# Four-layer graph network: normalized x transposed by block swaps in SBUF and VectorE, floored x1 less its mean on ScalarE

### Which function is being tuned?

```python
h = relu(LN(x));  x = x + L0(h, adj)   # relu(mask * (D^-1/2 (adj + I) D^-1/2 (h W^T + b)))
h = relu(LN(x));  x = x + L1(h, adj)   # softplus(LN(h)g+b @ W_self + (I - A_norm) @ LN(h)g+b @ W_neigh)
h = relu(LN(x));  x = x + L2(h, adj)   # A_norm @ (h W) + b
h = relu(LN(x));  x = x + L3(h)        # 1x1 conv, 17-tap conv, message passing with exp(-dist), GRU gates
return x
```

### What was edited?

`xh0` is now floored as it is made, has two buffers, and its 32x32 blocks are swapped by 16 DMAs from SBUF to SBUF into `h0b`; one VectorE transpose inside the blocks gives `h0t`. The four TensorE transposes and the PSUM eviction are gone. `cc` is `Relu(x1 + nm1)` on ScalarE, `nm1` being the negated mean from a small VectorE operation. The order of instructions within the steps is new on all five queues; the loads of the weights are issued one place later in the fill, and the raw weights share their memory with tiles that are used later. Small start-up semaphores are merged.

```diff
 # SyncE
-                if k == -3:
-                    load(0, 0)
+                p, q = s % 2, (s + 1) % 2
+                if on[-2]:
+                    sp.wait_ge(S["x4_done"], k - 2)
+                    sp.dma_start(out_g[k - 3], x4[:, q]).then_inc(x_stored[q], 16)
+                if on[4]:
+                    wait(sp, S["deg_done"], k + 2)
+                    sp.dma_start(adj_in[:, q], adj_g[k + 3]).then_inc(adj_loaded[q], 16)
+                if k == -2:
                     load_first()
                     load_constants()
-                if -3 <= k < NG - 4:
-                    load(k + 4, s % 2)
-                if k == -3:
+                if k == -1:
                     load_weights()
+                if on[4]:
+                    wait(sp, S["x1_done"], k + 2)
+                    sp.dma_start(x_in[:, q], x_g[k + 3]).then_inc(x_loaded[q], 16)
+                if on[3]:
+                    sp.wait_ge(S["xh0_done"], k + 3)
+                    wait(sp, S["h0t_done"], k + 1)
+                    swap_blocks(h0b[:, p], xh0[:, p], h0b_loaded[p])
+                if on[4]:
+                    wait(sp, S["adj_t_done"], k + 2)
+                    ... adj_b blocks of k + 3
+            def swap_blocks(dst, src, sem):
+                for b in range(BLOCKS):
+                    for c in range(BLOCKS):
+                        sp.dma_start(dst[c * BLOCK:(c + 1) * BLOCK, :, b * BLOCK:(b + 1) * BLOCK],
+                                     src[b * BLOCK:(b + 1) * BLOCK, :, c * BLOCK:(c + 1) * BLOCK]).then_inc(sem, 16)
 # ScalarE
-                    scaled(xh0, x_in[:, p], r0d, nm0, S["xh0_done"])
-                    act.wait_ge(S["h0t_psum"], k + 3)
-                    nc.scalar.activation(h0t[:], XA[:], ACT.Relu).then_inc(S["h0t_done"], 1)
+                    if k + 4 > 2:
+                        act.wait_ge(h0b_loaded[q], (u + p + 1) * 16 * BLOCKS * BLOCKS)
+                    scaled(xh0[:, q], x_in[:, q], r0d, nm0, S["xh0_done"], ACT.Relu)
+                    act.wait_ge(S["nm1_done"], k + 3)
+                    for g in range(G):
+                        last = nc.scalar.activation(cc[:, g], x1[:, g], ACT.Relu, bias=nm1[:, g:g + 1])
+                    last.then_inc(S["c_done"], 1)
 # VectorE
-                    for g in range(G):
-                        last = nc.vector.tensor_scalar(cc[:, g], x1[:, g], mv1[:, g, 0:1], mv1[:, g, 0:1], ALU.max, ALU.subtract)
-                    last.then_inc(S["c_done"], 1)
+                    nc.vector.tensor_scalar(nm1[:], mv1[:, :, 0], -1.0, None, ALU.mult).then_inc(S["nm1_done"], 1)
+                    dve.wait_ge(h0b_loaded[p], (u + 2) * 16 * BLOCKS * BLOCKS)
+                    nc.vector.transpose(h0t[:], h0b[:, p]).then_inc(S["h0t_done"], 1)
 # TensorE
-                    pe.wait_ge(S["xh0_done"], k + 4)
-                    transposes(XA, xh0).then_inc(S["h0t_psum"], 1)
```

More of the change, by code:

```diff
@@ L198, in graph_net @@
         xc_lo = sb("xc_lo", [P, G, P], f32r)
+        with nc.sbuf_tensor("w_raw", [P, N_SPLIT, P], f32) as w_raw:
+            pass
         ge = sb("ge", [P, 2, GP])
@@ L280, in graph_net, with wait @@
         x_stored = (S["x_stored_0"], S["x_stored_1"])
-        def wait(eng, sem, n):
+        h0b_loaded = S["h0b_loaded_0"], S["h0b_loaded_1"]
+        def wait(eng, sem, n, each=1):
             if n > 0:
-                eng.wait_ge(sem, min(n, NG))
+                eng.wait_ge(sem, each * min(n, NG))
         def steps(eng, body):
             def peeled(k):
-                body(k, k // 2, k % 4, {ahead: 1 <= k + ahead <= NG for ahead in range(-3, 6)})
-            for k in range(-4, NG + 4):
+                body(k, k // 2, k % 4, {ahead: 1 <= k + ahead <= NG for ahead in range(-8, 6)})
+            for k in range(-4, NG + 9):
                 peeled(k)
@@ L408, in body @@
                     nc.gpsimd.tensor_tensor(he[:], parity(ht[:, p], 0), pe_sb[:, 0], ALU.add).then_inc(S["he_done"], 1)
+                if on[2]:
+                    if k < 2:
+                        wait(pool, S["loads_consts"], N_CONSTS * 16)
+                    pool.wait_ge(S["x2_done"], k + 2)
+                    nc.gpsimd.tensor_tensor(x2b[:], x2[:], b2_bc[:].unsqueeze(1).broadcast_to([P, G, P]),
+                                            ALU.add).then_inc(S["x2b_done"], 1)
+                if on[3]:
+                    pool.wait_ge(S["pin1_done"], k + 3)
+                    nc.gpsimd.tensor_tensor(q1[:], pin1[:], neg_half[:, 0:G], ALU.pow).then_inc(S["q1_done"], 1)
                 if on[2]:
@@ new lines, in body @@
+                if on[1]:
+                    act.wait_ge(S["mp_done"], k + 1)
+                    nc.scalar.activation(msg[:], mp[:, :, 0:P], ACT.Relu).then_inc(S["msg_done"], 1)
+                if on[3]:
+                    act.wait_ge(S["nmq_done"], k + 3)
+                    scaled(z1, cc, q1, nmq, S["z1_done"])
+                if on[1]:
+                    act.wait_ge(S["dist_done"], k + 1)
+                    nc.scalar.activation(XB, XB, ACT.Exp, scale=2.0).then_inc(S["ex_done"], 1)
@@ new lines, in body @@
+                if on[0]:
+                    act.wait_ge(S["nl_done"], k)
+                    nc.scalar.activation(nq[:], ne[:], ACT.Exp, scale=-1.0).then_inc(S["nq_done"], 1)
+                if on[3]:
+                    if k < 2:
+                        act.wait_ge(S["loads_consts"], N_CONSTS * 16)
+                    act.wait_ge(S["z1t_psum"], k + 3)
+                    nc.scalar.activation(z1t[:], XA[:], ACT.Identity, bias=vec[:, 1:2], scale=vec[:, 0:1]).then_inc(S["z1t_done"], 1)
+                if on[4]:
+                    if k < 2:
+                        act.wait_ge(S["loads_first"], N_FIRST * 16)
+                    act.wait_ge(S["rsd_done"], k + 4)
+                    for g in range(G):
+                        last = nc.scalar.activation(bb[:, g], b0_bc[:], ACT.Copy, scale=rsd[:, g:g + 1])
+                    last.then_inc(S["bb_done"], 1)
@@ new lines, in body @@
+                if on[2]:
+                    act.wait_ge(S["nm3_done"], k + 2)
+                    scaled(xh3, x3[:, (s + 1) % 4], rs3, nm3, S["xh3_done"])
+                if on[1]:
+                    act.wait_ge(S["a3_done"], k + 1)
+                    nc.scalar.activation(xn_hi[:], GI[:], ACT.Copy).then_inc(S["xn_hi_done"], 1)
+                if on[3]:
+                    act.wait_ge(S["w1_done"], k + 3)
+                    nc.scalar.activation(self1[:], GH[:], ACT.Copy).then_inc(S["self1_done"], 1)
@@ L642, in body @@
-                if on[2]:
-                    dve.wait_ge(S["adj_t_done"], k + 2)
-                    wait(dve, S["crs_done"], k + 1)
-                    nc.vector.tensor_reduce(cin[:, 0:4], adj_t[:, (s + 1) % 4], AX.X, ALU.add).then_inc(S["cin0_done"], 1)
-                if on[0]:
+                    dve.wait_ge(S["c1_done"], k)
+                    nc.vector.tensor_tensor(inner(c1_lo), inner(c1), inner(c1_hi).bitcast(f32), ALU.subtract).then_inc(S["c1_lo_done"], 1)
                     dve.wait_ge(S["c1_done"], k)
@@ L674, in body @@
-                if on[3]:
-                    dve.wait_ge(S["r0d_done"], k + 3)
-                    nc.vector.scalar_tensor_tensor(nm0[:], mv0[:, :, 0], -1.0, r0d[:], ALU.mult, ALU.mult).then_inc(S["nm0_done"], 1)
-                if on[1]:
-                    dve.wait_ge(S["sp_done"], k + 1)
-                    nc.vector.tensor_tensor(x2[:], x1[:], sp[:], ALU.add).then_inc(S["x2_done"], 1)
                 if on[2]:
@@ L696, in body @@
                                                    ALU.mult).then_inc(S["ssq_done"], 1)
+                if on[3]:
+                    dve.wait_ge(S["mv0_done"], k + 3)
+                    nc.vector.tensor_scalar(pin0[:], mv0[:, :, 1], LN_EPS, None, ALU.add).then_inc(S["pin0_done"], 1)
                 if on[1]:
@@ L699, in body @@
                     nc.vector.tensor_scalar(pin2[:], mv2[:, :, 1], LN_EPS, None, ALU.add).then_inc(S["pin2_done"], 1)
+                if on[0]:
+                    dve.wait_ge(S["ssq_done"], k)
+                    nc.vector.tensor_reduce(mp[:, :, P:MP:MS - P], s_sq[:].unsqueeze(2).broadcast_to([P, G, 2, S_DIM]), AX.X,
+                                            ALU.add).then_inc(S["sq_done"], 1)
+                if on[3]:
+                    dve.wait_ge(adj_b_loaded[p], (u + 2) * 16 * BLOCKS)
+                    wait(dve, S["m3_done"], k - 1)
+                    nc.vector.transpose(adj_t[:, (s + 2) % 4], adj_b[:, p]).then_inc(S["adj_t_done"], 1)
                 if on[2]:
@@ L724, in body @@
                 if on[2]:
+                    dve.wait_ge(S["x1_done"], k + 2)
+                    bn(x1, st1, S["st1_done"])
+                if on[0]:
+                    dve.wait_ge(S["cs_done"], k)
+                    nc.vector.tensor_tensor(cs_lo[:], cs[:], cs_hi[:].bitcast(f32), ALU.subtract).then_inc(S["cs_lo_done"], 1)
+                if on[3]:
+                    dve.wait_ge(S["rs0_done"], k + 3)
```

(157 more changed lines are left out.)

439 lines of the change are left out of this document (132 added, 307 removed).

### What did one profiled run look like?

How to read it: one execution, slowest core, us unless ns; L and a number is a source line. 1 busy time by engine, 2 the same in 40 slices (tenths; PEclk the granted TensorE clock), 3 DMA queues, 4 the chain that set the end, 5 groups by cost and what they waited for, 6 DMA issues and landing times.

```text
span 939.8 us, 19550 instructions
## 1 busy us (share of the span) xinstructions
PE 880.6 (94%) x6368; PEld 825.1 (88%) x6368; DVE 848.5 (90%) x3282; ACT 801.4 (85%) x1794; POOL 351.3 (37%) x302
## 2 busy tenths in 40 slices
PE   2349999999999999999999999999999999999995
PEld 1348999999999999999999999999999999999984
DVE  4588999999999999999999999999999999999754
ACT  3547999999999999999998999999999999998863
POOL 3233443443434334334443444434434334342210
PEclk9959999999999999999999999999999999999997
DMA  6111111011112110211111011111110111200000
GB/s 168 34 34 35 35 47 46 16 43 45 36 46 47 46 42 17 46 35 46 46 46 46 30 29 46 35 46 46 46 47 14 44 44 37 47 12 13 12 12 23
DMA packets 120966, 37.19 MB, mean 40 GB/s; under 512 B 70048, under 2 KB 120608, under 8 KB 120736
## 3 DMA queue, kind: packets, MB, share of 16 engines
q1 hardware_dynamic: 120864, 35.94, 16.2%
HBM read 27.54 MB, written 8.39 MB: 38 GB/s over the span
## 4 chain that ended last, share of the span: by engine, by line
PE 90%; DVE 4%; ACT 3%; SPq 1%; issue 1%; DMA 1%; POOL 0%; DVEq 0%; ACTq 0%
PE bank_conv L862 12%; PE bank_conv L863 11%; PE bank_conv L864 11%; PE bank_c L855 9%; PE bank_a L855 6%; PE bank_a L849 5%; PE bank_hn L855 3%; PE bank_rb L964 3%; PE bank_in L855 3%; PE bank_rb L855 3%; PE bank_z L862 2%; PE bank_rb L863 2%; PE bank_z L864 2%; PE bank_rb L864 2%; PE bank_rb L862 2%; PE bank_z L863 2%
## 5 line engine op out<-in xcount | busy, mean ns | idle before, releaser
L862 PE MATMUL bank_conv<-c_hi,w_hi 128*128 128x264 f32 (+1 forms) x544 | 161.1, 296 | 1.2 <-DVE c_lo L661 1.2
L863 PE MATMUL bank_conv<-c_lo,w_hi 128*128 128x264 f32 (+1 forms) x544 | 156.1, 287 | 0.0
L864 PE MATMUL bank_conv<-c_hi,w_lo 128*128 128x264 f32 (+1 forms) x544 | 155.8, 286 | 0.0
L862 PEld LDWEIGHTS bank_conv<-c_hi,w_hi 128*128 128x128 f32 x544 | 102.6, 189 | 4.3 <-DVE c_lo L661 1.6
L863 PEld LDWEIGHTS bank_conv<-c_lo,w_hi 128*128 128x128 f32 x544 | 102.4, 188 | 4.2
L385 POOL TENSOR_TENSOR rsd<-pind,neg_half 128x8 f32<-128x8 f32 x32 | 52.4, 1636 | 140.1 <-DVE pind L834 140.1
L864 PEld LDWEIGHTS bank_conv<-c_hi,w_lo 128*128 128x128 f32 x544 | 102.6, 189 | 0.0
L862 PE MATMUL bank_conv<-cs_hi,w_hi 128*128 128x256 f32 x288 | 84.8, 295 | 0.0
L602 DVE BATCH_NORM_STATS2 st<-x 128x6 f32<-128x128 f32 x384 | 83.5, 281 | 1.2
L863 PE MATMUL bank_conv<-cs_lo,w_hi 128*128 128x256 f32 x288 | 82.4, 286 | 0.0
L864 PE MATMUL bank_conv<-cs_hi,w_lo 128*128 128x256 f32 x288 | 82.3, 286 | 0.0
(11 more groups left out here) (209 smaller groups left out, 3078.7 us busy)
## 6 DMA issues: line engine op xcount, KB each, us to landing
x_in<-in_x SPq DMA_DIRECT2D x32, 256.0 KB, 2.9
adj_in<-in_adj SPq DMA_DIRECT2D x32, 256.0 KB, 3.5
adj_b<-in_adj SPq DMA_DIRECT2D x128, 64.0 KB, 3.3
out<-x SPq DMA_DIRECT2D x32, 256.0 KB, 2.3
w_raw<-in_conv_t SPq DMA_DIRECT2D x1, 1088.0 KB, 5.5
w_raw<-in_ih_t SPq DMA_DIRECT2D x1, 384.0 KB, 5.2
w_raw<-in_hh_t SPq DMA_DIRECT2D x1, 192.0 KB, 4.9
b_bc<-in_rows SPq DMA_DIRECT2D x2, 64.0 KB, 3.4
```

The source lines that it names most:

```text
L862: nc.tensor.matmul(dst, w_hi[:, w], hi, start=start, stop=False)
L863: nc.tensor.matmul(dst, w_hi[:, w], lo, start=False, stop=False)
L864: return nc.tensor.matmul(dst, w_lo[:, w], hi, start=False, stop=stop)
```

### How fast was the old version?

| | |
|---|---|
| Time, median of 3 | 942.4 us (941.56 to 943.6) |
| Profiled execution: own time, span | 943.33 us, 939.8 us |
| PE busy (TensorE matmul) | 880.6 us, 94%, 6368 instructions |
| DVE busy (VectorE) | 848.5 us, 90%, 3282 |
| ACT busy (ScalarE) | 801.4 us, 85%, 1794 |
| POOL busy (GpSimd) | 351.3 us, 37%, 302 |
| DMA packets, bytes | 120966, 37.19 MB, mean 40 GB/s |
| Chain that ended last | PE 90%; DVE 4%; ACT 3% |
| x_in load, issue to landing | 2.9 us |

### What did the forecast say?

The prediction took TensorE to bound the kernel, with ScalarE or TensorE setting the step afterwards; 0.85 us less in each of 32 steps gave 942 - 27 + 2 = 917 us, range 904 to 934 us.

### What happened to the run time?

The edit cost 6.1% of the run time.

The changed kernel takes 999.4 us (median; 997.13 to 1005.24), the kernel before 942.2 us: a ratio of 1.061, 95% interval 1.057 to 1.066. It is 57 us slower. 917 us had been forecast.

What follows compares the result with a forecast made beforehand.

Steps and rivals of the forecast that it cites:

- The sixteen block copies go over DMA engines that are 16% busy and have about a step to land, so they are off the path: Block copies from xh0 to h0b, sixteen a step: predicted to add no time to the step.
- Four transposes are 4 x 273 = 1.09 us a step of TensorE: Four transposes taken off TensorE: predicted to save 1.09 us a step, leaving TensorE 25.9 us of work.
- ScalarE 25.7 to 26.1 us, VectorE 25.5 us; 0.1 to 0.2 us of waits that cannot hide: Predicted busy time per step after operations move between engines, plus waits from fixed queue orders; step taken as 26.15 us.
- The balance of the three engines: TensorE, VectorE and ScalarE before the change: 27.0, 26.1 and 24.7 us a step, within 2.3 us of each other.
- The later weights cost 0 to 5 us in the fill: In the fill, weights issued later behind waits: predicted to cost 0 to 5 us, entered as 2 us in the sum.
- The slower side: a chain between engines that does not close within a step, 27.3 us a step, 952 us: Strongest slower case: new order, ScalarE and VectorE near full, gives 27.3 us steps, 952 us; chance of slower 0.09.

### Why was the prediction wrong?

**The main cause.** Sixteen DMAs a step are issued one behind the other on SyncE's queue, 0.645 us apart, and they stand in a loop of dependences between `xh0` (normalized x) on ScalarE and `h0t` (its transpose) on VectorE. With four copies of the same bytes in the same 128-byte pieces (the exchange between groups of partitions left out) the kernel took 928.0 us against 999.4: 71 us less, and 1.5% faster than the kernel before. That it is the issuing and not the exchange is shown by two kernels that keep the exchange: with eight of the same sixteen copies issued on GpSimd's queue the kernel took 964.5 us and VectorE waited for the copies no more; with 32 copies of half the size it took 1384.7 us (one execution), of which 10.1 of 12.4 us more a step are the sixteen further issues and the rest comes with a slower TensorE.

**The sixteen block copies go over DMA engines that are 16% busy and have about a step to land, so they are off the path.** This is the step that failed, in both halves. The DMA engines were indeed idle enough (share 0.22 of the middle after the change), and a copy landed in 1.8 us. What was not priced is the queue that issues them: 16 issues take 10.3 us, and in a step without a long issue the last copy lands 11.6 us behind `xh0`. And the room was not a step of 27 us but 10.0 us, as the kernel with four copies shows (`xh0` ends at 509.0 us, `h0t` stands at 519.0 us and does not wait). `xh0` waits for statistics of the same step, and the products of `h0t` sit at a fixed place in TensorE's order. On the mean VectorE waited 2.0 us a step for the copies, which agrees with 28.52 - 26.58 = 1.94 us a step between sixteen and four copies; times 32 that is 62 of the 71 us. The trace of before could have told it: its timeline of SyncE issues four `adj_b` blocks in 2.12 us, 0.53 us each.

```profile
1.90 2.12 SPq L328 DMA_DIRECT2D adj_b<-in_adj  x4
```

The page DMA: Bandwidth & Descriptors of the Trainium skill, section Rules for kernel authors, says that transfers under 64 KB are mostly overhead, and that spreading DMAs over several issuing engines gains no bandwidth but only issue time. The trace agrees: a copy of 16 KB and one of 64 KB cost SyncE's queue the same, 0.645 and 0.66 us, and eight of the sixteen moved to GpSimd's queue took the kernel from 999.4 to 964.5 us at unchanged traffic (47 and 48 GB/s in the middle).

**Four transposes are 4 x 273 = 1.09 us a step of TensorE.** Mis-sized by more than two. 273 ns is the span of one instruction, and neighbours overlap: the row it was read from has 120 of them busy for 18.0 us, 0.15 us each. The chain of the kernel before shows what a set of four takes:

```profile
419.38 0.44 PE bank_rb L849 x4
419.82 0.44 PE bank_a L849 x4
```

0.44 us. TensorE is full in the kernel before and in that with four copies, and between them the step fell from 27.04 to 26.58 us: 0.46 us. So the best that the change could bring in the steady steps was 32 x 0.46 = 15 us, not 27, and 928.0 us is close to it: 13.6 us under the 941.5 us of before on that chip.

The page Perfetto Trace Analysis of the Trainium skill, section Identifying the Most-Contended Engine, says that the busy share of matmuls is not a good measure of how close a kernel is to the roofline, because pipelined instructions look smaller in the trace. Here the overlap misled the other way, an instruction looks larger than what it costs: 273 ns of span against 110 ns of pace (0.44/4). The measurement decides.

**ScalarE 25.7 to 26.1 us, VectorE 25.5 us; 0.1 to 0.2 us of waits that cannot hide.** The spans of the operations were as assumed (`cc` 390 ns, `h0t` 711 ns), but spans were added up here too, though neighbours overlap: four of `cc` keep ScalarE busy for 1.28 us, not 4 x 390 ns = 1.56 us. (The terms for VectorE add up to 25.6 us.) In the kernel with four copies ScalarE is busy 384.4 and VectorE 378.3 of 400 us, and TensorE 400.0 of 400: by 26.58 us a step that is 25.5 and 25.1 us for ScalarE and VectorE, and no wait was left on TensorE. The balance of the three engines, on which the prediction spent its care, decided nothing.

**The later weights cost 0 to 5 us in the fill.** Low, for the same reason as above. The weights are issued behind the first sixteen copies. SyncE's timeline of the changed kernel:

```profile
10.45 10.40 SPq L326 DMA_DIRECT2D h0b<-xh  x16
...
23.65 0.50 SPq L331 DMA_DIRECT2D w_raw<-in_conv_t  x1
```

They went out at 13.6 us before. The split of the weights then starts at 61.6 us instead of 56.1 (55.2 with four copies). 57 - 47 = 10 us of the loss lie outside the steady steps, against 1 us with four copies (32 x 0.46 = 14.7 us won in the steady steps, 13.6 in all). How the 10 us divide between the weights and the rest of the fill and the drain is open.

**The slower side: a chain between engines that does not close within a step, 27.3 us a step, 952 us.** Its mechanism, a chain that does not close, is what happened, but it was put down to engines near full, and in the changed kernel none is full (TensorE 375.4, ScalarE 356.1, VectorE 351.8 of 400 us). It got a chance of 9%, and 952 us is 47 us too little: the issues on the queue were not counted in it.

**The move of `cc` to ScalarE** is not the cause. Put back on VectorE with the sixteen copies kept, the kernel took 990.4 us, 9 us less, and VectorE's wait for the copies fell from 28.0 to 2.1 us in the middle, so `cc` has a small part in the loop; with four copies it sits on ScalarE and TensorE is full. **The new order** is not shown to cost anything by itself. With it, but with four TensorE transposes and a ScalarE eviction in place of the copies, the kernel took 957.5 us, 16 us over before. With four copies the same order leaves TensorE full at 26.58 us a step, and 0.44 us for the transposes would make that the 27.04 us of before. So the 16 us probably come from where the transposes and the eviction were put back; no run moved them.

### What carries over to other kernels?

Price a DMA three times: the bytes on the DMA engines, the landing, and the issue on the queue of the engine that issues it; many small copies that one consumer awaits cost their number times the issue interval in latency, however idle the DMA engines are. Then measure the room between the producer and the place of the consumer in the fixed orders, and do not take a pipeline step for it. When TensorE's instructions are dropped, count their pace along the chain, not their spans.

### What did the runs show of the hardware?

- The interval between issues of SBUF-to-SBUF copies on SyncE hardly depends on size: 0.64 us for 8 KB (20.40/32), 0.645 us for 16 KB, 0.66 us for 64 KB over 128 partitions (2.65/4). Loads from HBM are issued faster: 0.53 us for an `adj_b` block of 64 KB (2.12/4), 0.37 to 0.44 us for 256 KB in the steady steps. In about every second step one of the copies' issues took 0.9 to 1.7 us.
- GpSimd issued eight such copies in 4.39 us, 0.55 us each, no slower than SyncE.
- Copies from SBUF to SBUF across groups of partitions landed 1.8 us behind the start of their issue, sooner than the loads of the changed kernel, 2.4 us and more.
- Shortening one loop between engines exposed the next: moving `xh0` ahead by 1.9 us gave back 0.5 us a step, as `z2t` came to be waited for.
- TensorE transposes of 128x128 f32 follow each other every 0.11 us (0.44/4), though the profile gives each a span of 273 ns.
- Behind waits of about 12 us TensorE ran at a granted clock of 0.50 (516 to 518 us with 32 copies), and the eight W0 products took 2.05 us instead of 1.13.
